# Contiguous DRAM pieces, and a closer second half in the last block of a mixture-of-experts kernel

**Profile.** How to read it: one execution, slowest core, us unless ns; L and a number is a source line. 1 busy time by engine, 2 the same in 40 slices (tenths; PEclk the granted TensorE clock), 3 DMA queues, 4 the chain that set the end, 5 groups by cost and what they waited for, 6 DMA issues and landing times.

```text
span 94.8 us, 1343 instructions
## 1 busy us (share of the span) xinstructions
PE 89.9 (95%) x419; PEld 73.3 (77%) x419; DVE 72.2 (76%) x129; ACT 67.5 (71%) x120; POOL 43.6 (46%) x47
## 2 busy tenths in 40 slices
PE   5997999999999999999999999999999999999880
PEld 5976766887778878888888888888888888889770
DVE  1358599999649999972799969799687978699530
ACT  2664679796797649659888788778778877879300
POOL 3134999925008999775050550514513432505500
PEclk9999999999999999999999999999999999999999
DMA  1999800000000000149886676554567657400111
GB/s 45 246 277 354 353 17 0 0 0 7 0 0 0 3 0 0 31 126 318 302 301 200 221 185 204 200 179 187 205 182 182 204 199 205 175 0 36 74 55 55
DMA packets 7397, 12.64 MB, mean 133 GB/s; under 512 B 960, under 2 KB 1984, under 8 KB 7392
## 3 DMA queue, kind: packets, MB, share of 16 engines
q1 hardware_dynamic: 6960, 12.24, 39.6%
q10 hardware_dynamic: 432, 0.33, 1.0%
HBM read 11.45 MB, written 1.11 MB: 133 GB/s over the span
## 4 chain that ended last, share of the span: by engine, by line
PE 89%; DVE 2%; ACT 2%; issue 2%; POOLq 1%; POOL 1%; DVEq 0%
PE up_ps L576 12%; PE up_ps L580 12%; PE up_ps L577 12%; PE acc_ps L576 11%; PE acc_ps L580 11%; PE acc_ps L577 11%; PE acc_ps L588 4%; PE misc_ps L580 2%; PE misc_ps L576 2%; PE misc_ps L577 2%; PE misc_ps L583 2%; POOLq L86 1%; POOL hid_lo L507 1%; PE misc_ps L671 1%; PE misc_ps L672 1%
## 5 line engine op out<-in xcount | busy, mean ns | idle before, releaser
L507 POOL TENSOR_TENSOR hid_lo<-hidden,hid_hi 128x512 fp32r<-128x512 f32 x20 | 25.9, 1296 | 39.0 <-ACT hid_hi L267 39.0
L576 PE MATMUL up_ps<-x_hi,up_hi 128*128 128x512 f32 x50 | 21.1, 423 | 0.0
L576 PE MATMUL acc_ps<-hid_hi,down_hi 128*128 128x512 f32 (+1 forms) x56 | 20.1, 359 | 0.3 <-POOL hid_lo L507 0.3
L580 PE MATMUL acc_ps<-hid_hi,down_lo 128*128 128x512 f32 (+1 forms) x56 | 20.2, 360 | 0.0
L577 PE MATMUL acc_ps<-hid_lo,down_hi 128*128 128x512 f32 (+1 forms) x56 | 20.1, 359 | 0.0
L580 PE MATMUL up_ps<-x_hi,up_lo 128*128 128x512 f32 x50 | 19.8, 396 | 0.0
L577 PE MATMUL up_ps<-x_lo,up_hi 128*128 128x512 f32 x50 | 19.6, 392 | 0.0
L267 ACT ACTIVATE hid_hi<-hidden 128x512 fp32r<-128x512 f32 x28 | 17.5, 625 | 2.5 <-DVE hidden L348 2.5
L335 ACT ACTIVATE up_ps<-up_ps 128x512 f32<-128x512 f32 x20 | 11.6, 582 | 5.5 <-PE up_ps L580 5.5
L348 DVE TENSOR_TENSOR hidden<-activated,up_ps 128x512 f32<-128x512 f32 x16 | 10.9, 681 | 3.4 <-ACT activated L297 2.1
L297 ACT ACTIVATE activated<-up_ps 128x512 f32<-128x512 f32 x16 | 9.5, 593 | 5.2 <-PE up_ps L580 4.0
(11 more groups left out here) (106 smaller groups left out, 127.1 us busy)
## 6 DMA issues: line engine op xcount, KB each, us to landing
gate_wide<-gate_dram SPq DMA_DIRECT2D x32, 256.0 KB, 3.6
x<-xT SPq DMA_DIRECT2D x3, 256.0 KB, 5.0
outT<-xy SPq DMA_DIRECT2D x3, 256.0 KB, 3.5
up_w<-w_up SPq DMA_DIRECT2D x1, 512.0 KB, 6.3
down_w<-w_down SPq DMA_DIRECT2D x1, 512.0 KB, 7.0
x<-xT SPq DMA_DIRECT2D x2, 128.0 KB, 3.3
up_w<-w_up SPq DMA_DIRECT2D x1, 256.0 KB, 5.2
down_w<-w_down SPq DMA_DIRECT2D x1, 256.0 KB, 5.4
```

Of the source, the lines that this page charges most:

```text
L507: return nc.gpsimd.tensor_tensor(out, full, upper, ALU.subtract)
L576: nc.tensor.matmul(out, w_hi, v_hi, start=first, stop=False)
L580: return nc.tensor.matmul(out, w_lo, v_hi, start=False, stop=last)
```

**Old kernel.**

- median of 3 runs: 97.33 us
- the profiled execution's own time: 97.19 us
- its span in the profile: 94.8 us
- TensorE busy: 89.9 us (95%)
- VectorE, ScalarE, GpSimd busy: 72.2, 67.5, 43.6 us
- granted TensorE clock: full in every slice
- x half (128 KB), issue to landing: 3.3 us
- last two stores (128 KB each), issue to landing: 1.9 us

**Reference program.**

```python
ys = cond / sqrt(128)
d = rsqrt((ys * ys) @ (w0 * w0) + 1e-8)                    # by batch of 32 tokens
x1 = x + ((x * ys) @ w0) * d
for e in range(2):                                         # shared, 256 hidden features each
    h = silu(x1 @ s_w1[e].T) * (x1 @ s_w3[e].T)
    shared += h @ s_w2[e].T / 2
for e in range(8):                                         # routed, 128 hidden features each
    routed += gelu(x1 @ r_w1[e].T) @ r_w2[e].T * gates[:, e:e + 1]   # top 2 of 8, normalised
out = x1 + (shared + routed) / 4
```

**Patch.** Each load of x and of the split weight arrays now reads a DRAM array, or a range of whole rows of one, that is contiguous; the output is kept in DRAM as four contiguous blocks of 128 x 512 (the last block is still stored as two halves of its columns). The order of the issues is the same. `LAG` goes from 3 to 2. In the last block's down product the passes are ordered upper x upper, lower weights x upper, upper weights x lower, and the wait for an expert's lower part stands just ahead of the third pass of the first half, not ahead of the expert's first matmul. The host reorders the arrays accordingly.

```diff
-LAG = 3
+LAG = 2
...
+        def in_dram(pieces, i):
+            return pieces[i * C:(i + 1) * C, :]
...
             for h in range(2):
-                sp.dma_start(x[:, half(h)], xT[:, half(h)]).then_inc(in_x0[h], 16)
-            sp.dma_start(up_w[:, 2 * C:4 * C], w_up[:, 2 * C:4 * C]).then_inc(in_up_s[1], 16)
-            sp.dma_start(x[:, tok(1)], xT[:, tok(1)]).then_inc(in_x[1], 16)
-            sp.dma_start(up_w[:, 4 * C:SH], w_up[:, 4 * C:SH]).then_inc(in_up_s[2], 16)
+                sp.dma_start(x[:, half(h)], in_dram(x_halves, h)).then_inc(in_x0[h], 16)
+            sp.dma_start(up_w[:, 2 * C:4 * C], in_dram(w_up_pairs, 1)).then_inc(in_up_s[1], 16)
+            sp.dma_start(x[:, tok(1)], in_dram(x_blocks, 0)).then_inc(in_x[1], 16)
+            sp.dma_start(up_w[:, 4 * C:SH], w_up_shared).then_inc(in_up_s[2], 16)
...
-                sp.dma_start(outT[:, tok(b)], result[:, tok(b)]).then_inc(out_done, 16)
+                sp.dma_start(in_dram(out_blocks, b), result[:, tok(b)]).then_inc(out_done, 16)
             sp.wait_ge(acc_taken, 2 * NB)
-            sp.dma_start(outT[:, last_half(0)], result[:, last_half(0)]).then_inc(out_done, 16)
+            sp.dma_start(in_dram(out_blocks, NB - 1)[:, half(0)], result[:, last_half(0)]).then_inc(out_done, 16)
...
             act.wait_ge(acc_taken, 2 * NB + 1)
-            act.dma_start(outT[:, last_half(1)], result[:, last_half(1)]).then_inc(out_done, 16)
+            act.dma_start(in_dram(out_blocks, NB - 1)[:, half(1)], result[:, last_half(1)]).then_inc(out_done, 16)
...
             def routed_down(b, e):
                 if e == 0:
                     pe.wait_ge(acc_taken, NB + b - 1)
                 pe.wait_ge(hi_done, NS + E * b + e + 1)
-                if e in POOL_EXPERTS:
-                    pe.wait_ge(lo_pool, POOL_LOWS + len(POOL_EXPERTS) * b + pool_experts(e))
-                else:
-                    pe.wait_ge(lo_dve, NS - POOL_LOWS + (E - len(POOL_EXPERTS)) * b + e + 1 - pool_experts(e))
                 if b == NB - 1:
                     last_block_down(e)
                     return
+                wait_routed_low(b, e)
                 down(acc_ps[:, b % 2, :], bass.ds(SD + e * C, C), e % RING, e == 0, e == E - 1)
...
-                last = three_passes(last_ps[h], down_hi[:, weights], down_lo[:, weights], hid_hi[:, e % RING, half(h)],
-                                    hid_lo[:, e % RING, half(h)], first=e == 0, last=e == E - 1)
+                upper, lower = hid_hi[:, e % RING, half(h)], hid_lo[:, e % RING, half(h)]
+                nc.tensor.matmul(last_ps[h], down_hi[:, weights], upper, start=e == 0, stop=False)
+                nc.tensor.matmul(last_ps[h], down_lo[:, weights], upper, start=False, stop=False)
+                if h == 0:
+                    wait_routed_low(NB - 1, e)
+                last = nc.tensor.matmul(last_ps[h], down_hi[:, weights], lower, start=False, stop=e == E - 1)
```

More of the change, by code:

```diff
@@ L81, with build @@
 POOL_LOWS = sum(low_on_pool(n) for n in range(NS))
-def build(nc, xT, cond_rows_in, w0, w_up, w_down, small_rows, outT):
+def build(nc, x_halves, x_blocks, cond_rows_in, w0, w_up_pairs, w_up_shared, w_up_routed, w_down_shared, w_down_routed, small_rows, out_blocks):
     gate_dram = nc.dram_tensor("gate_dram", (NB * E, BLK), F32, kind="Internal").ap()
@@ L234, in _ @@
             for h in range(2):
-                sp.dma_start(x[:, half(h)], xT[:, half(h)]).then_inc(in_x0[h], 16)
-            sp.dma_start(up_w[:, 2 * C:4 * C], w_up[:, 2 * C:4 * C]).then_inc(in_up_s[1], 16)
-            sp.dma_start(x[:, tok(1)], xT[:, tok(1)]).then_inc(in_x[1], 16)
-            sp.dma_start(up_w[:, 4 * C:SH], w_up[:, 4 * C:SH]).then_inc(in_up_s[2], 16)
+                sp.dma_start(x[:, half(h)], in_dram(x_halves, h)).then_inc(in_x0[h], 16)
+            sp.dma_start(up_w[:, 2 * C:4 * C], in_dram(w_up_pairs, 1)).then_inc(in_up_s[1], 16)
+            sp.dma_start(x[:, tok(1)], in_dram(x_blocks, 0)).then_inc(in_x[1], 16)
+            sp.dma_start(up_w[:, 4 * C:SH], w_up_shared).then_inc(in_up_s[2], 16)
             sp.dma_start(small[:], small_rows).then_inc(in_small, 16)
             for b in range(2, NB):
[L241 to L244, removed]
+                sp.dma_start(x[:, tok(b)], in_dram(x_blocks, b - 1)).then_inc(in_x[b], 16)
+            sp.dma_start(down_w[:, 0:SD], w_down_shared).then_inc(in_down_s, 16)
+            sp.dma_start(up_w[:, SH:], w_up_routed).then_inc(in_up_r, 16)
+            sp.dma_start(down_w[:, SD:], w_down_routed).then_inc(in_down_r, 16)
             sp.wait_ge(gate_rows_done, 1)
@@ L263, in _ @@
             act.dma_start(mod_w[:], w0).then_inc(in_mod_w, 16)
-            act.dma_start(up_w[:, 0:2 * C], w_up[:, 0:2 * C]).then_inc(in_up_s[0], 16)
+            act.dma_start(up_w[:, 0:2 * C], in_dram(w_up_pairs, 0)).then_inc(in_up_s[0], 16)
             def copy(out, in_):
@@ L729, in routed_up, with wait_routed_low @@
                              x1_hi[:, tok(b)], x1_lo[:, tok(b)]).then_inc(pre_ready, 1)
+            def wait_routed_low(b, e):
+                if e in POOL_EXPERTS:
+                    pe.wait_ge(lo_pool, POOL_LOWS + len(POOL_EXPERTS) * b + pool_experts(e))
+                else:
+                    pe.wait_ge(lo_dve, NS - POOL_LOWS + (E - len(POOL_EXPERTS)) * b + e + 1 - pool_experts(e))
             def routed_down(b, e):
@@ L787 @@
     router = a["L1_cond_W_router"]
+    x_rows = a["x"].reshape(N, C)
     arrays = {
-        "xT": a["x"].reshape(N, C).T,
+        "x_halves": x_rows[:BLK].reshape(2, HALF, C).transpose(0, 2, 1).reshape(2 * C, HALF),
+        "x_blocks": x_rows[BLK:].reshape(NB - 1, BLK, C).transpose(0, 2, 1).reshape((NB - 1) * C, BLK),
         "cond_rows_in": np.concatenate([a["cond_1024"].T, router[:, C:].T], axis=1),
         "w0": a["L0_cond_weight"],
-        "w_up": np.concatenate([shared_up, routed_up]).T,
-        "w_down": down.reshape(C, (CH + E) * C),
+        "w_up_pairs": shared_up[:4 * C].reshape(2, 2 * C, C).transpose(0, 2, 1).reshape(2 * C, 2 * C),
+        "w_up_shared": shared_up[4 * C:].T,
+        "w_up_routed": routed_up.T,
+        "w_down_shared": down[:, :CH].reshape(C, CH * C),
+        "w_down_routed": down[:, CH:].reshape(C, E * C),
         "small_rows": np.concatenate([
@@ L802 @@
     args = [nc.dram_tensor(k, v.shape, mybir.dt.from_np(v.dtype), kind="ExternalInput").ap() for k, v in arrays.items()]
-    out = nc.dram_tensor("outT", (C, N), F32, kind="ExternalOutput").ap()
+    out = nc.dram_tensor("out_blocks", (NB * C, BLK), F32, kind="ExternalOutput").ap()
     build(nc, *args, out)
     r = run_bass_kernel_spmd(nc, [arrays], core_ids=[0])
-    return r.results[0]["outT"].T.reshape(BATCH, SEQ, C)
+    return r.results[0]["out_blocks"].reshape(NB, C, BLK).transpose(0, 2, 1).reshape(BATCH, SEQ, C)
```

**Estimate beforehand.** The prediction took TensorE to set the time. With nothing for loads and stores, the tail's 0.49 us gap and some hundredths of restart gave 97.33 - 0.55 = 96.8 us; it predicted 96.78 us, range 96.40 to 97.10.

**Effect.** Run time went down by 0.87%.

The kernel takes 96.47 us (median of 6 runs, 96.35 to 96.59) against 97.23 us before (6 runs): 0.76 us less by the medians, ratio 0.9913 with a 95% interval of 0.9895 to 0.9932, which is 0.66 to 1.02 us. The profiled execution took 96.40 us, its span 93.9 us.

A forecast was written before the change was run, and what follows sets the result against it.

The forecast's parts named there:

- the filled wait of TensorE in the last block: Last block's down product: ready matmuls fill TensorE's 0.49 us gap before expert 6's lower part, and no new wait opens.
- five matmuls that could run ahead of the wait: Last block's tail: three second-half matmuls of expert 3 and two of expert 6, 5 x 0.12 = 0.6 us of ready work.
- The tail's size: End of the last block: the whole 0.49 us gap lies on the path to the last store, plus some hundredths for restart.
- the stores' term: Last stores at the kernel's end: they keep 1.9 us to landing; their shorter stride counts as nothing, perhaps a tenth.
- The way to no gain that the prediction named: Two last stores: 0.35 us closer; if the second queues behind the first, that is given back, time near 97.2 us.
- Counting the loads as nothing: Opening and later loads: contiguous loads gain nothing, as loads do not end last at the opening and later ones hide behind TensorE.

**Why the prediction was right in its mechanism and short in its size.**

**The main cause is the filled wait of TensorE in the last block, and it was foreseen.** Before the change TensorE stood still once near the end: its matmuls of 256 columns started at 88.79 and then at 89.40 us, because the next expert's first matmul waited for GpSimd's lower part, which only its third pass needs. The change has two edits to the tail: the second half of the block runs two experts behind the first and not three, and the wait stands ahead of the third pass. With these two put into the old kernel alone, transfers left as they were, the time fell from 97.20 to 96.71 us and the wait was gone from TensorE's list. The stretch from the last block's first down matmul to the last VectorE operation took 7.61 us before and 7.03 us in each of the five traces with both edits, 0.58 us less.

**It is the ready work in front of the wait that fills the gap.** The prediction counted five matmuls that could run ahead of the wait, three of the second half and two of expert 6, at 0.12 us each. With only the three (the closer second half, the wait where it was) that stretch took 7.27 us, 0.34 us less; the time fell from 97.20 to 96.86 us, and 0.17 us of the gap was left. Three times the measured spacing of 0.113 us is 0.34 us. That the time fell by the same 0.34 us is partly luck, as its interval runs from 0.03 to 0.50 us.

**The tail's size was nearly right.** The prediction took 0.49 us for the gap and some hundredths for TensorE's restart behind it, 0.55 us in its sum. The restart is in the trace of before: the matmul at 89.40 ran 0.36 us where its neighbours ran 0.28, and the next started 0.19 us later and not 0.11. That makes 0.50 + 0.08 = 0.58 us.

**The step that failed is the stores' term.** The prediction counted the shorter stride of the last stores as nothing, perhaps a tenth. From the issue of the last store to the end of the span it took 2.32 to 2.33 us in all four traces with strided output and 2.13 to 2.15 us in all four with contiguous output, whatever else was changed: about 0.18 us, all of it behind the last engine operation, where nothing hides it. 0.58 us of tail and 0.17 us of landing make 0.75 us; measured were 97.23 - 96.47 = 0.76 us, and 97.16 - 96.50 = 0.66 us in a second measurement. That the first agrees to 0.01 us is luck, as its interval runs from 0.66 to 1.02 us. The stores' term is shown by the traces, not by the times: with every transfer contiguous and the old tail the kernel took 97.06 us against 97.20 us, ratio 0.9994 (0.9974 to 1.0014), which holds both 0 and 0.17 us. The forecast of 96.78 us had 0.45 us of gain against the 97.23 us, since the kernel before was itself measured 0.10 us lower by more runs.

**The way to no gain that the prediction named did not come about.** It had the two last stores 0.35 us closer and the second queuing behind the first. They did come closer, from 92.52 - 91.15 = 1.37 us to 91.77 - 90.74 = 1.03 us, but with strided output at that same distance (91.95 - 90.93 = 1.02 us) the landing stayed at 2.33 us.

**Counting the loads as nothing is not refuted, but its reading was too firm.** The prediction said that at the opening the loads are not what ends last, from one trace in which VectorE scaled x at 4.86 us with no idle time. In another trace with strided loads it began at 5.00 us, as the halves of x landed 3.7 us after their issue, and the last block started at 84.67 us and not at 84.45 to 84.47 as in the two other traces with strided loads and as late a clock. Contiguous halves landed in 2.5 to 2.9 us, strided ones in 3.1 to 3.7 us. Whether that shortens the median could not be told from the times. The 0.17 us by which the last block started earlier after the change (84.28 against 84.45 us) need not come from the loads: with strided loads it started at 84.31 us in a trace whose first record of TensorE's full clock starts at 4.95 us, against 6.38 us before and 5.59 us after the change, and that moment differed from trace to trace.

**What to carry to other kernels.**

Where TensorE waits for one operand of a split product, move that wait to the pass that reads it, and count the independent matmuls that are ready ahead of it against the gap, one by one; here three took 0.34 us off, and five filled the gap and took 0.58 us off with the restart. A last store's landing lies bare at the end of a kernel, so its layout in DRAM is worth a term of its own in the sum, also where every earlier transfer is hidden. A transfer that arrives just in time in one trace is not proved harmless; look at the margin, and at a second trace. Before an earlier opening is credited to the loads, see in each trace when the clock became full.

**What the runs showed of the hardware.**

A store of 128 rows of 1 KB landed faster when the rows lay 2 KB apart in DRAM (within contiguous blocks) than 8 KB apart: by the page's medians 1.7 to 1.8 us against 1.9 us, and 0.18 us in the time from issue to the end of the span. Why was not tried.

TensorE's first matmuls of x, two for each half of 256 columns in fp32, changed speed at a moment that differed from trace to trace. Its timeline before the change:

```profile
5.86 0.63 PE L598 MATMUL acc_ps<-xy,mod_w 128*128 128x256 f32 x1
...
6.29 0.42 PE L598 MATMUL misc_ps<-xy,mod_w 128*128 128x256 f32 x1
```

and after it:

```profile
5.73 0.38 PE L602 MATMUL acc_ps<-xy,mod_w 128*128 128x256 f32 x1
...
5.95 0.38 PE L602 MATMUL misc_ps<-xy,mod_w 128*128 128x256 f32 x1
```

The matmuls stand 6.29 - 5.86 = 0.43 us apart in the first and 5.95 - 5.73 = 0.22 us in the second, a factor of two, as between TensorE's levels of 1.2 and 2.4 GHz. The trace's own records of the granted clock begin with the full level, at 6.38 us in the first and at 5.59 us in the second, and each change of spacing falls there. For the time before its first record a trace holds no level, and the profile shows that stretch as 1.00; so a granted clock that reads full in every slice says nothing of the first microseconds here. The filler matmuls ahead of x, 10 from 1.2 us and 7 from 3.8 us, started alike to 0.01 us in both, so the shift does not come from what TensorE had done.

Over the eight traces the first record starts at 4.67 to 7.20 us and the first matmul of x's second half at 5.81 to 6.50 us. The two with the earliest full clock (4.67 and 4.95 us) are the two earliest there, at 5.82 and 5.81 us, one with contiguous and one with strided loads. The Trainium skill, "TensorE: Matmul & The Clock Gate", in its Part 1 on the clock gate, calls the warm-up "run-variable": the same kernel has a different number of slow matmuls from run to run. The traces agree as far as they go: four kernels with the same instructions and the same strided loads up to there reached x's second half at 5.81, 6.29, 6.30 and 6.50 us (the last with a late load), while the one kernel that was traced twice did so at 5.95 and 5.92 us.
